# Eight q/k writes a batch, a new order in the SyncE queue, and TensorE side work in smaller pieces

### Which function is being tuned?

```python
x = x + _layernorm(attn(_layernorm(x)))
# attn(x): qkv = (layernorm(x)*gamma + beta) @ W_qkv.T + b_qkv
scores = jnp.einsum('bhqd,bhkd->bhqk', q, k) / jnp.sqrt(HD)
probs = jax.nn.softmax(scores, axis=-1)
ctx = jnp.einsum('bhqk,bhkd->bhqd', probs, v)
# attn returns x + ctx @ W_out.T + b_out
x = x + _layernorm(ffn(_layernorm(x)))   # ffn: top 2 of 8 experts, silu(x Wg) * (x Wu), Wd
```

### What does the change do?

- `write_qk` writes each of q and k of a half with two transfers over all 128 partitions, the high part once with a repeated source for its two copies: 8 transfers a batch where there were 24. The DRAM tensor's layout and the source views of `stack` follow it; the bytes stay the same.
- In SyncE's queue `max_rows` of group 2 goes ahead of `stack` of the next batch's group 0, and `max_rows` of the next batch's group 0 ahead of `stack` of its group 2.
- GpSimd issues the two residual loads ahead of the store of `xn2`; the sum with the bias stays behind that store.
- On TensorE each q/k, v and output projection and the router's product is cut into two pieces in different turns, the other uses move to other turns, and v's second half goes from step 0 of the batch to step 15 of the one before.
- ScalarE and VectorE take their side work in given turns, at most one in a turn, and `z`, `y`, `stats4` and `xn2` one quarter in each of four turns instead of four in a row.

```diff
-def split3(pe, out, stat_hi, stat_lo, mov_hi, mov_lo):
+def split3(pe, out, stat_hi, stat_lo, mov_hi, mov_lo, chunks=(0, 1)):
 
 
     n = len(stat_hi)
-    for c in range(n):
+    for c in chunks:
...
 USES = [
-    (0, "mt", 1, 0), (0, "v", 1, 0), (0, "zt", 0, 1),
-    (1, "cx", 3, -1), (1, "zt", 1, 1),
-    (2, "qk", 0, 1),
-    (3, "qk", 1, 1), (3, "cn", 0, -1),
-    (4, "mt", 2, 0), (4, "cn", 1, -1),
-    (5, "cx", 0, 0), (5, "xt", 0, -2),
-    (6, "out", 0, -1),
-    (7, "out", 1, -1),
-    (8, "mt", 3, 0), (8, "xt", 1, -2),
-    (9, "cx", 1, 0),
-    (10, "qk", 2, 1),
-    (11, "qk", 3, 1),
-    (12, "mt", 0, 1), (12, "lg", 0, -2),
-    (13, "cx", 2, 0), (13, "ct", 0, -3),
-    (14, "v", 0, 1),
+    (0, "mt", 1, 0, (2,)), (0, "zt", 0, 1, (3,)),
+    (1, "zt", 1, 1, (0,)), (1, "cx", 3, -1, (2,)),
+    (2, "qk", 0, 1, (0, 2)),
+    (3, "qk", 1, 1, (0, 2)), (3, "cn", 0, -1, (3,)),
+    (4, "cn", 1, -1, (0,)), (4, "mt", 2, 0, (2,)),
+    (5, "xt", 0, -2, (0,)), (5, "cx", 0, 0, (2,)),
+    (6, "out", 0, -1, (0, 2)),
+    (7, "out", 1, -1, (0, 2)),
+    (8, "xt", 1, -2, (0,)), (8, "mt", 3, 0, (2,)),
+    (9, "cx", 1, 0, (2,)),
+    (10, "qk", 2, 1, (0, 2)),
+    (11, "qk", 3, 1, (0, 2)),
+    (12, "lg", 0, -2, (0, 3)), (12, "mt", 0, 1, (2,)),
+    (13, "ct", 0, -3, (0,)), (13, "cx", 2, 0, (2,)),
+    (14, "v", 0, 1, (2, 3)),
+    (15, "v", 1, 1, (2, 3)),
...
-WRITES = 12 * 16
+WRITES = 4 * 16
...
-                    for r, src in enumerate((qk_hi, qk_lo, qk_hi) if k else (qk_hi, qk_hi, qk_lo)):
-                        for a in range(2):
-                            sp.dma_start(qk_d[k, c, a, r], src[a * HALF:(a + 1) * HALF, 2 * c + k, :].bitcast(F32)).then_inc(qk_w[c], 16)
+                    rows_of = qk_d[k, c].rearrange("r p n -> p r n")
+                    twice = rows_of[:, 0:3:2, :] if k else rows_of[:, 0:2, :]
+                    once = rows_of[:, 1, :] if k else rows_of[:, 2, :]
+                    sp.dma_start(twice, qk_hi[:, 2 * c + k, :].bitcast(F32).unsqueeze(1).to_broadcast([P, 2, 512])).then_inc(qk_w[c], 16)
+                    sp.dma_start(once, qk_lo[:, 2 * c + k, :].bitcast(F32)).then_inc(qk_w[c], 16)
...
-                            src = qk_d[k, c, a].rearrange("r (d s) n -> (r d) (s n)", s=4)[:, g % 2 * 1024:(g % 2 + 1) * 1024]
+                            src = qk_d[k, c, :, a * HALF:(a + 1) * HALF].rearrange("r (d s) n -> r d (s n)", s=4)[:, :, g % 2 * 1024:(g % 2 + 1) * 1024]
...
                         write_qk(b + 1, 0, 0)
                         write_qk(b + 1, 0, 1)
-                        stack(b + 1, 0, 16 * (n + 1))
                     if there(b, 0):
                         max_rows(b, 2, n + 2)
                     if there(b, 1):
+                        stack(b + 1, 0, 16 * (n + 1))
                         stack(b + 1, 1, 16 * (n + 2))
                     if there(b, 0):
                         max_rows(b, 3, n + 3)
                     if there(b, 1):
                         write_qk(b + 1, 1, 0)
                         write_qk(b + 1, 1, 1)
+                        max_rows(b + 1, 0, n + 4)
                         stack(b + 1, 2, 16 * (n + 3))
...
+                def residual_sum(i):
...
+                    ahead_of_drain = isinstance(b, int) and b == B
+                    if there(b, -1) and not ahead_of_drain:
+                        residual(b - 1)
                     if there(b, -2):
                         i = b - 2
                         wait(pool, xn_lo, i + 1)
                         carry(pool, pool_passed)
                         pool.dma_start(rows(xn2_d, i), xn_s[:].rearrange("p t a h -> p t (a h)")).then_inc(xn2_out, 16)
-                    if there(b, -1) and not (isinstance(b, int) and b == B):
-                        residual(b - 1)
+                    if there(b, -1) and not ahead_of_drain:
+                        residual_sum(b - 1)
...
+                def use(b, kind, i, d, piece, pieces):
+
+                    bank = bank_for(b, kind, i) if piece == 0 else misc[BANK[kind, i]]
                     if kind == "zt":
                         wait(pe, z_done, 4 * (d + 1))
                         last = turn(bank, z, i)
                     elif kind == "qk":
-                        wait(pe, free["zt"], 2 * (d + 1))
+                        wait(pe, free["zt"], 2 * d + piece + 1)
                         col = (i % 2) * 256 + (i // 2) * P
                         last = split3(te, bank[:], [W["wq_hi"][:, c, col:col + P] for c in range(2)],
                                       [W["wq_lo"][:, c, col:col + P] for c in range(2)],
-                                      [z_hi[:, c, :] for c in range(2)], [z_lo[:, c, :] for c in range(2)])
+                                      [z_hi[:, c, :] for c in range(2)], [z_lo[:, c, :] for c in range(2)], (piece,))
...
+                        if piece == 0:
+                            wait(pe, free["zt"], 2 * (d + 1))
+                        tk = slice((2 * i + piece) * P, (2 * i + piece + 1) * P)
...
+                    if piece == pieces - 1:
+                        last.then_inc(full[kind], 1)
...
-                    uses = [u for u in USES if u[0] == s]
-                    for n, (_, kind, i, lag) in enumerate(uses):
-                        if r == turn_of("pe", kind, n) and there(b, lag):
-                            use(b, kind, i, b + lag)
+                    for at, kind, i, lag, slots in USES:
+                        if at == s and r in slots and there(b, lag):
+                            use(b, kind, i, b + lag, slots.index(r), len(slots))
...
+                        if t == 0:
+                            wait(act, rstd[1], 6 * (d + 1))
+                            wait(act, full["zt"], 2 * d)
+                        wait(act, y_done, 4 * d + t + 1)
+                        sc.activation(z[:, t, :], y[:, t, :], ACT.Copy, scale=r2[:, t:t + 1]).then_inc(z_done, 1)
...
-                    0: [("v", 0, 0), ("probs", 0, -3), ("ctx", 3, -1)], 1: [("v", 1, 0), ("zt", 0, 1)],
-                    2: [("zt", 1, 1), ("xn_hi", 0, -2)], 3: [("qk", 0, 1)], 4: [("qk", 1, 1), ("cn", 0, -1), ("ctx", 0, 0)],
-                    5: [("cn", 1, -1)],
-                    6: [("xt", 0, -2)], 8: [("ctx", 1, 0)], 9: [("xt", 1, -2)], 10: [("less", 0, -3)], 11: [("qk", 2, 1)],
-                    12: [("qk", 3, 1), ("ctx", 2, 0)], 13: [("lg", 0, -2)], 14: [("ct", 0, -3), ("z", 0, 2)],
+                    (0, 0): ("probs", 0, -3), (0, 2): ("v", 1, 0), (0, 3): ("ctx", 3, -1),
+                    (1, 0): ("zt", 0, 1), (1, 2): ("zt", 1, 1), (2, 2): ("xn_hi", 0, -2),
+                    (3, 0): ("qk", 0, 1), (3, 3): ("qk", 1, 1),
+                    (4, 0): ("cn", 0, -1), (4, 2): ("cn", 1, -1), (4, 3): ("ctx", 0, 0), (5, 3): ("xt", 0, -2),
+                    (8, 3): ("ctx", 1, 0), (9, 0): ("xt", 1, -2), (10, 1): ("less", 0, -3), (10, 3): ("qk", 2, 1),
+                    (11, 3): ("qk", 3, 1), (12, 3): ("ctx", 2, 0), (13, 0): ("lg", 0, -2), (14, 0): ("ct", 0, -3),
+                    (15, 1): ("v", 0, 1),
                 }
+                spread = {14: ("z", 0, 2)}
...
-                    0: [("xn2", 0, -2)], 1: [("mt", 1, 0), ("zt", 0, 1)], 2: [("cx", 3, -1), ("zt", 1, 1)],
-                    3: [("qk", 0, 1), ("xn_lo", 0, -2)], 4: [("qk", 1, 1), ("cn", 0, -1)],
-                    5: [("mt", 2, 0), ("cn", 1, -1)], 6: [("cx", 0, 0)],
-                    7: [("out", 0, -1), ("stats1", 0, 2)], 8: [("out", 1, -1)], 9: [("mt", 3, 0), ("stats3", 0, -1)],
-                    10: [("cx", 1, 0)], 11: [("qk", 2, 1), ("lna", 0, -1)], 12: [("qk", 3, 1), ("y", 0, 2)],
-                    13: [("mt", 0, 1), ("stats4", 0, -1)], 14: [("cx", 2, 0)],
+                    (1, 0): ("mt", 1, 0), (1, 1): ("zt", 0, 1), (1, 3): ("zt", 1, 1), (2, 0): ("cx", 3, -1),
+                    (3, 1): ("qk", 0, 1), (3, 3): ("xn_lo", 0, -2), (4, 0): ("qk", 1, 1), (4, 2): ("cn", 0, -1),
+                    (5, 0): ("cn", 1, -1), (5, 1): ("mt", 2, 0), (6, 0): ("cx", 0, 0),
+                    (7, 0): ("out", 0, -1), (8, 0): ("out", 1, -1), (9, 0): ("mt", 3, 0), (10, 0): ("cx", 1, 0),
+                    (11, 1): ("qk", 2, 1), (12, 0): ("qk", 3, 1), (13, 0): ("mt", 0, 1), (14, 0): ("cx", 2, 0),
                 }
+                spread = {0: ("xn2", 0, -2), 7: ("stats1", 0, 2), 9: ("stats3", 0, -1), 11: ("lna", 0, -1),
+                          12: ("y", 0, 2), 13: ("stats4", 0, -1)}
...
-    qk_d, mt_d = dram("qk_d", [2, 2, 2, KR // HD, HALF, S]), dram("mt_d", [2, HG * S])
+    qk_d, mt_d = dram("qk_d", [2, 2, KR // HD, P, S]), dram("mt_d", [2, HG * S])
```

More of the change, by code:

```diff
@@ L256 @@
 NB = 3
-BY_TILE = ("stats1", "stats3", "stats4", "y", "lna", "xn2")
-SPREAD = ("stats1", "stats3", "lna")
 CONTEXT_AT = 1
 STACK = 4 * 16
-WRITES = 12 * 16
+WRITES = 4 * 16
 LOADED = (2 * 9 + 4) * 16
[L264 to L272, removed]
+BANK = {(kind, i): n % NB for n, (_, kind, i, _, _) in enumerate(USES)}
```

(43 more changed lines are left out.)

### Where does the old version spend its time?

The page is one execution under the profiler, slowest core; times in us unless marked ns, Lnnn a source line. Parts: engine busy times, 40 slices in busy tenths (PEclk is TensorE's granted clock), DMA queues, the critical chain, the costliest instruction groups (busy, mean ns, idle before and its releaser), DMA issues. The chain is left out here.

```text
span 2118.1 us, 40516 instructions
## 1 busy us (share of the span) xinstructions
PE 1729.3 (82%) x11404; PEld 1072.8 (51%) x11404; DVE 1349.8 (64%) x2818; ACT 1043.0 (49%) x1877; POOL 874.7 (41%) x1104
## 2 busy tenths in 40 slices
PE   2578888889989889899888888712999999999940
PEld 1233344444444444444444444412888888888840
DVE  5566877877878888887888878561333333333338
ACT  1145556556566566566556556630434444444425
POOL 3001111243244234233333323474566666666648
PEclk9578788998899899898999899755999999999975
DMA  5545554564554545545446445442588776666648
GB/s 158 133 116 163 166 153 106 127 156 102 135 145 115 142 126 124 141 116 135 131 116 157 109 107 152 121 149 41 88 169 166 121 103 101 104 100 100 103 86 271
DMA packets 247660, 273.13 MB, mean 129 GB/s; under 512 B 121904, under 2 KB 185392, under 8 KB 247408
## 3 DMA queue, kind: packets, MB, share of 16 engines
q1 hardware_dynamic: 177024, 154.81, 30.8%
q0 software_dynamic: 45040, 87.33, 19.6%
q10 hardware_dynamic: 25472, 29.36, 4.3%
HBM read 138.91 MB, written 113.87 MB: 119 GB/s over the span
## 5 line engine op out<-in xcount | busy, mean ns | idle before, releaser
L832 ACT ACTIVATE probs<-stp 128x512 f32<-128x512 f32 x1024 | 572.3, 598 | 534.9 <-PE stp L730 529.7
L1052 DVE TENSOR_REDUCE a_mx<-sm 128x1 f32<-128x512 f32 x1024 | 681.5, 683 | 230.1 <-PE sm L722 228.2
L722 PE MATMUL sm<-k_st,q_st 48*128 48x512 f32 x1024 | 476.8, 520 | 121.1 <-DVE a_mx L1052 83.5
L730 PE MATMUL stp<-q_st,k_st 50*128 50x512 f32 x1024 | 466.1, 523 | 32.9 <-DMA q_st<-mt_d 30.4
L722 PEld LDWEIGHTS sm<-k_st,q_st 48*128 48x128 f32 x1024 | 191.0, 207 | 493.9 <-DVE a_mx L1052 292.0
L700 PE MATMUL cacc<-probs,v_aug 128*32 128x512 f32 x2048 | 317.8, 697 | 1.3 <-ACT probs L832 1.2
L1348 DVE SCALAR_TENSOR_TENSOR e_h<-ps_u,u_scale,e_sg 128x512 f32<-128x512 f32 x142 | 106.6, 751 | 321.4 <-PE ps_u L1268 321.4
L1238 POOL DMA_INDIRECT sum_d<-e_yw,e_pair x142 | 226.4, 1595 | 173.4 <-ACT e_yw L1322 143.0
L730 PEld LDWEIGHTS stp<-q_st,k_st 50*128 50x128 f32 x1024 | 185.9, 207 | 51.7 <-issue 20.0
L1266 PE MATMUL ps_g<-e_x_t,we_hi 128*128 128x256 f16 x568 | 155.6, 274 | 48.4 <-DMA e_x_t<-e_xg 48.3
L1311 ACT ACTIVATE e_sg<-ps_g,g_scale 128x512 f32<-128x512 f32 x142 | 97.5, 687 | 191.4 <-PE ps_g L1268 184.1
(11 more groups left out here) (199 smaller groups left out, 2984.3 us busy)
## 6 DMA issues: line engine op xcount, KB each, us to landing
qk_d<-qk_hi SPq DMA_DIRECT2D x256, 128.0 KB, 2.4
q_st<-qk_d SPq DMA_DIRECT2D x128, 192.0 KB, 3.5
k_st<-qk_d SPq DMA_DIRECT2D x128, 192.0 KB, 4.4
qk_d<-qk_lo SPq DMA_DIRECT2D x128, 128.0 KB, 3.9
y_d<-a_y POOLq DMA_DIRECT2D x16, 512.0 KB, 4.7
a_xp<-in_L_attn_hidden_states POOLq DMA_DIRECT2D x16, 512.0 KB, 8.1
a_yp<-y_d POOLq DMA_DIRECT2D x16, 512.0 KB, 9.1
sum_d<-zeros SPq DMA_DIRECT2D x16, 512.0 KB, 4.0
```

Source lines behind the costliest of these rows:

```text
L722: te.matmul(sm[r % 2][:], q_st[at:at + KR, ga, slot, t * P:(t + 1) * P], k_st[at:at + KR, ga, slot, :], start=True, stop=True).then_inc(sm ...
L730: te.matmul(stp[r % 2][:], k_st[at:at + KM, g, r // 2, j * P:(j + 1) * P], q_st[at:at + KM, g, r // 2, :], start=True, stop=True).then_inc ...
L832: sc.activation(probs[:, j % 2, r, :], stp[r % 2][:], ACT.Exp, scale=HD ** -0.5).then_inc(exp_done, 1)
L1052: ve.reduce_max(mx[:, ga % 2, row:row + 1], sm[r % 2][:], AX_X).then_inc(max_done[r % 2], 1)
```

### What were the times without the change?

| what | value |
|---|---|
| time, median of 3 runs | 2109.0 us (2106.87 to 2117.04) |
| profiled execution, its own time | 2119.62 us |
| its span | 2118.1 us |
| mean granted TensorE clock, of full speed | 0.876 |
| busy in the span: TensorE | 1729.3 us, 82% |
| VectorE | 1349.8 us, 64% |
| ScalarE | 1043.0 us, 49% |
| GpSimd | 874.7 us, 41% |
| busy from 200 to 1350 us: TensorE | 1021.77 us of 1150 |
| VectorE | 927.82 us |
| ScalarE | 679.30 us |

### What happened to the run time?

Change in run time: +17.4%.

The changed kernel takes 2482.22 us (median of 4 runs, 2469.64 to 2496.27), the kernel before beside it 2107.93 us (2104.80 to 2117.04). The ratio is 1.1741, with a 95% interval of 1.1698 to 1.1785: 17% slower, where 2054 us was forecast.

The account below looks back on a forecast made before the run. Attention was taken as bound by TensorE together with the round trips through its two pairs of PSUM buffers. 2109 less 25 (queue order) less 30 (pieces) gave about 2054 us, range 2010 to 2100 us.

Parts of the forecast that it names:

- the bytes and the instructions stay the same: Whole kernel: with instructions and bytes unchanged, the gain cannot be much larger than the waits.
- the stack leaves no sooner than its writes land: SyncE's queue: the reason for taking 25 us of the about 32 us of waits in 16 batches.
- The queue's order: SyncE's queue at step 8: maxima rows issued ahead of the next stack leave some microseconds sooner, saving 25 us.
- the wait for k: TensorE at step 8: 14 stops for the k operand, 9.6 us in all, counted among waits that should nearly all go.
- The 16 fewer issues: SyncE's queue: 16 fewer issues ahead of the maxima rows help them leave some microseconds sooner.
- The case on the other side: SyncE's queue: next batch's group 0 stack lands late behind the maxima's DRAM round trip; 2 us stall a batch, about 2125 us.
- The pieces: TensorE's eight cut projections a batch: each saves 0.2 to 0.3 us of waiting for maxima, about 30 us in 16 batches.
- Turns and quarters: VectorE and ScalarE: spreading the quarters adds little; the sooner residual loads add nothing, as no row of TensorE waits for them.

### Why was the prediction wrong?

**The main cause is the new source view of the stacked q and k reads, and the prediction priced it at nothing.** It said that the bytes and the instructions stay the same and that the stack leaves no sooner than its writes land; it took for granted that a read lands as fast as before. The step that failed is this: the view's outermost dimension went from 48 rows to 3, and the read then ran on about three of sixteen DMA engines. The DMA share while a stack is read fell from 0.98 to 0.19, and the rate from 231 to 72 GB/s. In the longest stall of the steady stretch, one stack, 768 KB in four reads, let its tile start 20.5 us after the issue of its last pair in place of 4.9 us; other transfers took a part of that, but in its last 4 us the DMA share was 0.19. A batch reads four stacks, and TensorE stood still for up to 13.2 us at a group's start. With nothing but the DRAM layout and this view put into the kernel before, it took 2453.8 us against 2119.7 us, a ratio of 1.157 of the change's 1.174. With each read of the changed kernel cut in three, so that its outermost dimension was 16, the ratio fell to 1.024 (1.035 by the median of all its executions); with the old transfers put back it fell to 0.996. That it is the number of engines, and nothing else in a view of three dimensions, rests on the share, 0.19 where three of sixteen are 0.1875: no run kept three dimensions with a longer outermost one.

The stall was paid twice. The changed kernel and the one with the old transfers put back differ in the transfers alone, and between them the span grows by 359.2 us: 214.0 us is idle time of TensorE, and 145.2 us is the same 11404 matmuls, busy for longer at a clock of 0.794 in place of 0.872 of full speed. Against the kernel before, TensorE's busy time grew by 210.3 us; 65.1 us of these came with the rest of the change, at nearly the same clock (0.876 to 0.872), and are no effect of the stall.

**The queue's order: right in direction, and near in size partly by luck.** The prediction gave 25 us to sending the maxima rows ahead of the next stack. Alone it brought 36 us by the ratio (0.9829, interval 0.9773 to 0.9885; 2119.7 to 2082.1 us). The wait for those rows, 21.9 us on the transposed score tiles in the steady stretch, went as forecast. But the prediction also counted the wait for k, 9.6 us, as nearly gone, and it grew to 25.6 us, as the stack now stands behind the rows. The two together fell by only 5.9 us. Of the 36.1 us by which the profiled span is shorter, 5.8 us is idle time of TensorE and 30.3 us is shorter busy time: the granted clock was 0.887 for 0.876, and 0.886 to 0.892 in all four executions, where the kernel before had 0.870 to 0.885. So the step that failed is that the gain was to be waits saved; why the clock was higher, no run separates. The 16 fewer issues that the prediction set ahead of the rows are those of a whole batch; 8 fewer stand between two sets of rows, and with all 24 writes kept the wait was gone too. The case on the other side, that this order makes the stack late and costs time, was real in kind but was outweighed. The prediction looked for the way to lose in the order of the queue and did not ask it of the read's shape, which the same lines of the diff changed.

**The pieces: forecast as about 30 us by themselves, from a wait that was read wrongly.** The prediction said that behind an uncut output projection TensorE finds VectorE idle and waits 1.03 us. In the kernel before, VectorE was held up there:

```profile
1010.27 2.38 POOL L555 TENSOR_TENSOR a_yp<-a_yp,bo 128x1024 f32<-128x1024 f32 x1 [8.53 <-DMA a_yp<-y_d]
1010.68 2.01 DVE L964 TENSOR_TENSOR a_pick<-a_pick,first 128x32 f32<-128x32 f32 x1
1012.61 1.28 DVE L1052 TENSOR_REDUCE a_mx<-sm 128x1 f32<-128x512 f32 x2
```

A small step of the router, 0.19 us by its median, took 2.01 us and ended as GpSimd's sum for the residual ended; only then came the two maxima, and TensorE's next tile at 1013.35 us. From 200 to 1350 us such a step was stretched to between 1.02 and 2.31 us 11 times, each time until 0.04 to 0.06 us after the end of that sum, and 9 times TensorE then waited for a maximum, 8.6 us in all. So the step that failed is that this wait was put down to the whole projection, and a quarter of it spread over all eight projections of a batch.

What the cuts did was measured twice. With the transfers of before, a kernel with the change's order, turns and cuts stood at 0.9962, and the same with whole projections at 1.0091: there the cuts saved 27 us. Put on top of the order alone, with the projections moved from turn 3 to turns 0 and 2 and all other work in its old turns, they cost 38 us (0.9829 to 1.0007). In the profiled executions TensorE's idle time fell in both cases, by 25.7 and by 8.7 us, and its busy time rose, by 19.3 and by 51.8 us; in one step of each, a q projection took 1.58 us whole and 1.77 us in two pieces. The prediction gave a cut no such cost. That what a cut brings depends on the turns around it is likely and not shown, as the second case also moved the projections.

**Turns and quarters: forecast to add little, and they cost about 55 us.** This is the difference between the kernel with the order alone (0.9829) and the one with order, turns, quarters and residual loads but whole projections (1.0091). In the profiled executions TensorE's idle time is 31.4 us less in the second and its busy time 76.1 us more, at a clock of 0.873 for 0.887, so the loss is not one of waiting. One thing is seen: in every batch the first quarter of `y` now falls beside GpSimd's sum of 2.37 us and takes up to 1.57 us in place of 0.40, and TensorE waits up to 1.23 us for the maximum behind it, 14.5 us from 200 to 1350 us. How the rest divides among TensorE's turns, ScalarE's turns and the earlier residual loads was not separated.

**What the wide writes cost or save stays open.** The kernel with wide writes and reads cut in three had 32 more reads a batch to issue, at 0.45 us each, so its ratio of 1.024 beside 0.996 for the old transfers is no measure of the writes.

### What carries over to other kernels?

When a diff changes a DMA's view, look at the outermost dimension of both sides before counting transfers or bytes: here the same bytes in the same number of reads came at less than a third of the rate. To have fewer writes, choose a layout from which the reads still begin with a multiple of sixteen rows (48 and 16 in the runs here), and read the DMA share in a window that holds only that transfer. Moving side work on one engine is not neutral for another: see what the neighbouring engines run in the turn it moves to. Before a wait is put down to the instruction ahead of it, look at what the engine waited for was doing. And measure each part of a bundled change alone, as here the order of a few lines brought 1.7% and the rest took it back.

### What did the runs show of the hardware?

- A transfer's issue held SyncE's queue longer for the view of three dimensions (0.75 us a read, 1.51 us for two) than for the flat one (0.89 us for two), with the same bytes.
- A VectorE instruction of 0.40 us took 1.57 us beside a GpSimd sum and ended within 0.2 us of its end; where the same instruction started after the sum, in the kernel before and in the one with the order alone, it never took over 0.42 us. Another, of 0.19 us, took 1.02 to 2.31 us and ended within 0.06 us of the end of a sum. The Trainium skill, "SBUF — State Buffer", section "SBUF: two separate sides", states an exclusive lock on a port pair of SBUF that VectorE and GpSimd share, taken by VectorE for instructions with two inputs in SBUF among others, and held for a whole instruction; these times agree with it.
- A wide write was no slower to issue than a narrow one: 0.40 us in the queue for one of 512 KB over 128 partitions and 0.45 us for one of 256 KB, against 1.24 us for two of 128 KB over 64 partitions.
